# A fused two-layer cross-attention kernel: another order in the tail, and users of a transposed batch one slot later

**Profiler page.** How to read it: one execution, slowest core, us unless ns; L and a number is a source line. 1 busy time by engine, 2 the same in 40 slices (tenths; PEclk the granted TensorE clock), 3 DMA queues, 4 the chain that set the end, 5 groups by cost and what they waited for, 6 DMA issues and landing times.

```text
span 496.8 us, 7499 instructions
## 1 busy us (share of the span) xinstructions
PE 444.3 (89%) x2687; PEld 204.6 (41%) x2687; DVE 324.8 (65%) x594; ACT 302.9 (61%) x591; POOL 132.1 (27%) x217
## 2 busy tenths in 40 slices
PE   5689898999988999899999998989899979798887
PEld 4324232233322233232232333445355646466665
DVE  5567768777797779868677766776769566314300
ACT  2113476778774786777676658667668558766031
POOL 6205530325354326322225412412210110100100
PEclk9878899999997999999899999999999999999789
DMA  6881266126221251532502228432031200000000
GB/s 229 233 244 37 83 158 141 55 57 132 80 86 34 64 97 37 149 102 65 156 9 86 64 76 265 150 91 79 7 101 35 79 12 1 3 21 1 0 21 22
DMA packets 35290, 41.78 MB, mean 84 GB/s; under 512 B 4016, under 2 KB 30356, under 8 KB 34164
## 3 DMA queue, kind: packets, MB, share of 16 engines
q1 hardware_dynamic: 33052, 39.95, 28.9%
q10 hardware_dynamic: 2200, 1.33, 0.9%
HBM read 25.38 MB, written 15.60 MB: 82 GB/s over the span
## 4 chain that ended last, share of the span: by engine, by line
PE 68%; ACT 10%; DVE 10%; issue 5%; DMA 5%; SPq 1%; ACTq 0%; DVEq 0%
PE sc L1135 12%; PE outp L1187 9%; PE st L1155 6%; PE misc L1218 5%; PE outp L1190 5%; PE misc L1292 5%; PE misc L1300 5%; DVE mx L872 5%; PE st L1161 4%; ACT pt L1001 4%; PE misc L1211 3%; PE misc L1240 3%; PE misc L1205 3%; PE misc L1265 3%; DMA wk<-in_Wk 2%
## 5 line engine op out<-in xcount | busy, mean ns | idle before, releaser
L872 DVE TENSOR_REDUCE mx<-sc 128x1 f32<-128x512 f32 x384 | 246.7, 685 | 102.9 <-PE sc L1135 102.6
L1001 ACT ACTIVATE pt<-st 128x512 f32<-128x512 f32 x256 | 146.5, 601 | 73.7 <-PE st L1155 72.7
L1001 ACT ACTIVATE pt<-st,kmcol 128x512 f32<-128x512 f32 x128 | 86.2, 691 | 49.3 <-PE st L1161 48.7
L1135 PE MATMUL sc<-stack 48*128 48x512 bf16 (+1 forms) x320 | 106.3, 396 | 5.5 <-DVE mx L872 4.8
L1155 PE MATMUL st<-stack 51*128 51x512 bf16 x256 | 89.0, 392 | 5.5 <-ACT pt L1001 4.3
L1187 PE MATMUL outp<-pt,vs 128*9 128x512 f32 x512 | 69.2, 613 | 0.0
L1135 PEld LDWEIGHTS sc<-stack 48*128 48x128 bf16 (+1 forms) x320 | 22.5, 95 | 81.4 <-DVE mx L872 62.1
L786 POOL CAST mparts<-mx 128x16 bf16<-128x16 f32 x24 | 5.1, 214 | 180.2 <-DVE mx L872 179.8
L1218 PE MATMUL misc<-cxT,wk 128*128 128x256 f32 x96 | 31.6, 457 | 6.4 <-DMA wk<-in_Wk 6.4
L1292 PE MATMUL misc<-fT,wmlp 128*128 128x256 f32 x128 | 33.1, 397 | 3.8 <-ACT fT L1053 3.8
L1190 PE MATMUL outp<-pt,vs 128*17 128x256 f32 x512 | 35.3, 390 | 0.0
(11 more groups left out here) (93 smaller groups left out, 492.8 us busy)
## 6 DMA issues: line engine op xcount, KB each, us to landing
kd<-parts SPq DMA_DIRECT2D x48, 128.0 KB
qd<-parts SPq DMA_DIRECT2D x45, 128.0 KB
ks<-kd SPq DMA_DIRECT2D x4, 800.0 KB
stack<-kd SPq DMA_DIRECT2D x4, 800.0 KB
stack<-qd SPq DMA_DIRECT2D x6, 384.0 KB, 7.0
cxT<-in_ctxT SPq DMA_DIRECT2D x4, 512.0 KB, 4.6
wmlp<-in_mask SPq DMA_DIRECT2D x1, 2048.0 KB, 8.3
qs<-qd SPq DMA_DIRECT2D x4, 400.0 KB
```

The lines of the kernel that those rows point to most:

```text
L872: dve.tensor_reduce(mx[:, n % 2, c:c + 1], sc[k % SR][:], AX.X, ALU.max, negate=True).then_inc(s_sr, 1)
L1001: act.activation(pt[:, s % 3, j, :], stb[k % TR][:], ACT.Exp, bias=bias).then_inc(s_ex, 1)
L1135: ins = pe.matmul(sc[k % SR][:], left, right, start=True, stop=not more)
```

**Old kernel.**

| | before |
|---|---|
| median of 3 runs | 495.34 us (494.43 to 495.98) |
| the profiled execution's own time | 498.61 us |
| its span in the trace | 496.8 us |
| mean granted TensorE clock | 0.959 |
| TensorE (PE) busy | 444.3 us, 89% |
| VectorE (DVE) busy | 324.8 us, 65% |
| ScalarE (ACT) busy | 302.9 us, 61% |
| GpSimd (POOL) busy | 132.1 us, 27% |
| TensorE's share of the chain that ended last | 68% |

**Computes.**

```python
# layer 0: 32 query heads on 8 key heads of width 8; layer 1: 16 heads of width 16
x = layernorm(attention0(x, ctx, mask) @ Wo + bo + x) * gamma + beta
h = attention1(layernorm(x) * ln1_w + ln1_b, ctx, keymask) @ cproj_w + cproj_b + x
y = layernorm(h) * ln2_w + ln2_b
y = gelu(y @ fc_w + fc_b, approximate=True)      # tanh form, inner width 1024
return h + y @ proj_w + proj_b
```

**Modification.**

- The last unit's transposes `o` fall due two slots earlier, the last batch's `a1` one slot after them; in the last batch `a1` waits for `f2` of the batch before instead of `f3`, `w1` for that `f3`, and moments, centring, `y2` and `f` follow `w1` at shorter distances.
- In the other batches users of a transposed batch (`w0`, `q1`, `w1`, `f`) stand two slots behind it instead of one.
- A first-MLP product later than slot 413 uses ScalarE's gelu, whatever its batch; only the others are counted in the tanh path. `p` of a batch may follow such an `f3` after one slot instead of five.
- In VectorE's program the outputs of `p0` and `p1` come behind moments and centring of the same slot; in GpSimd's, the inverse deviation comes ahead of the biased residual.
- The last batch's transposed attention output goes into the gelu buffer `u` instead of `fT`.
- A split on GpSimd that would meet a norm step moves one slot behind it.

```diff
+BY_TANH = SLOTS + LB - 3
...
-    small += [(EVACUATE[n] + 3, "o", n) for n in range(len(UNITS))]
+    small += [(EVACUATE[n] + (3 if n < len(UNITS) - 1 else 1), "o", n) for n in range(len(UNITS))]
...
-                 "a0": lambda: [(("o", last[0]), 2)] + ([(("q1", b - 1), 0)] if b else []), "w0": lambda: [(("a0", b), 1)],
-                 "y1": ..., "q1": lambda: [(("y1", b), 1)],
-                 "a1": lambda: [(("o", last[1]), 2), (("f3", b - 1) if b else ("q1", B - 1), 0)], "w1": lambda: [(("a1", b), 1)],
-                 "y2": lambda: [(("w1", b), NORM_AT + 3)], "f": lambda: [(("y2", b), 1)] + ...
-                 "p": lambda: [(("f3", b), 1 if b == B - 1 else GELU_AT[1] + 2)] + ...
+                 "a0": lambda: [(("o", last[0]), 2)] + ([(("q1", b - 1), 0)] if b else []), "w0": lambda: [(("a0", b), 2)],
+                 "y1": ..., "q1": lambda: [(("y1", b), 2)],
+                 "a1": lambda: [(("o", last[1]), 2 - (b == B - 1)), (("f2" if b == B - 1 else "f3", b - 1) if b else ("q1", B - 1), 0)], "w1": lambda: [(("a1", b), 2)] + ([(("f3", b - 1), 0)] if b == B - 1 else []),
+                 "y2": lambda: [(("w1", b), NORM_AT + 2 if b < B - 1 else 1)], "f": lambda: [(("y2", b), 2 if b < B - 1 else 1)] + ...
+                 "p": lambda: [(("f3", b), 1 if used[f"f3", b] > BY_TANH else GELU_AT[1] + 2) if ("f3", b) in used else (("f3", b), 0)] + ...
...
-        bank_free[bank_of[op]] = used[op] + 2 + (...)
+        bank_free[bank_of[op]] = used[op] + (1 if op[0] in ("f0", "f1", "f2", "f3") else 2) + (...)
...
 def split_at(i):
-    return at if at < 0 else at + FULL_AT + 1 if at % UNIT_SLOTS <= 5 else UNIT_SLOTS * -(-at // UNIT_SLOTS)
+    if at < 0:
+        return at
+    t = at + FULL_AT + 1 if at % UNIT_SLOTS <= 5 else UNIT_SLOTS * -(-at // UNIT_SLOTS)
+    for c in sorted(f(AT["w0", b]) for b in range(B) for f in (affine_at, centre_at)):
+        if t - 1 <= c <= t + 4:
+            t = c + 1
+    return t
...
-                   **{(2, b): AT["w1", b] + 1 for b in range(B)}}
+                   **{(2, b): AT["w1", b] + (b < B - 1) for b in range(B)}}
-                  **{(2, b): AT["w1", b] + NORM_AT for b in range(B)}}
+                  **{(2, b): AT["w1", b] + (NORM_AT if b < B - 1 else 1) for b in range(B)}}
...
 # GpSimd: inv_std(b, i) of a slot now ahead of the slot's w1 residual
 # VectorE: the block for p0 and p1 now behind the blocks for MOMENTS and CENTRE
 # VectorE and ScalarE, tanh path:
-                    if b < B - 1:
+                    if (n, b) in TANHS:
...
 # ScalarE
-                        freed(act.copy(fT[:].rearrange("p c q -> p (c q)"), m[:]), n, b)
+                        if n == "a1" and b == B - 1:
+                            await_(act, s_g, len(TANHS))
+                            freed(act.copy(u[:, 0, :], m[:]), n, b)
+                        else:
+                            freed(act.copy(fT[:].rearrange("p c q -> p (c q)"), m[:]), n, b)
...
-                            if b == B - 1:
+                            if (n, b) not in TANHS:
                                 ins = act.activation(o, x, ACT.Gelu_apprx_tanh, bias=c1("fcb", 2 * i + k))
...
 # TensorE
-                    ins = to_model(m, wo0 if n == "w0" else wc1, a)
+                    of = u[:, 0, :].rearrange("p (c q) -> p c q", c=C) if (n, b) == ("w1", B - 1) else fT
+                    ins = to_model(m, wo0 if n == "w0" else wc1, a, of)
...
-                    if a == 0 and b < B - 1:
-                        pe.wait_ge(s_g, (b + 1) * len(FC))
-                    elif a == 0:
-                        emptied(pe, b, *FC)
+                    if a == 0:
+                        await_(pe, s_g, max((gelus(f, c) for f, c in TANHS if c == b), default=0))
+                        emptied(pe, b, *(f for f in FC if (f, b) not in TANHS))
```

More of the change, by code:

```diff
@@ L146, in ready @@
                  "q0": lambda: [(("k0", b), 0), (("q0", b - 1), 12)], "v": lambda: [(("k0", b), 0)], "k1": lambda: [(("k0", b), 0)],
-                 "a0": lambda: [(("o", last[0]), 2)] + ([(("q1", b - 1), 0)] if b else []), "w0": lambda: [(("a0", b), 1)],
-                 "y1": lambda: [(("w0", b), centre_at(used["w0", b]) - used["w0", b] + 2)] if ("w0", b) in used else [(("w0", b), 0)], "q1": lambda: [(("y1", b), 1)],
-                 "a1": lambda: [(("o", last[1]), 2), (("f3", b - 1) if b else ("q1", B - 1), 0)], "w1": lambda: [(("a1", b), 1)],
-                 "y2": lambda: [(("w1", b), NORM_AT + 3)], "f": lambda: [(("y2", b), 1)] + ([(("p1", b - 1), 0)] if b else []) + [((f"f{i}", b), GELU_AT[1] if i + 2 == int(n[1]) else 0) for i in range(int(n[1]))],
-                 "p": lambda: [(("f3", b), 1 if b == B - 1 else GELU_AT[1] + 2)] + [((f"p{i}", b), 0) for i in range(int(n[1]))], "c0": lambda: []}
+                 "a0": lambda: [(("o", last[0]), 2)] + ([(("q1", b - 1), 0)] if b else []), "w0": lambda: [(("a0", b), 2)],
+                 "y1": lambda: [(("w0", b), centre_at(used["w0", b]) - used["w0", b] + 2)] if ("w0", b) in used else [(("w0", b), 0)], "q1": lambda: [(("y1", b), 2)],
+                 "a1": lambda: [(("o", last[1]), 2 - (b == B - 1)), (("f2" if b == B - 1 else "f3", b - 1) if b else ("q1", B - 1), 0)], "w1": lambda: [(("a1", b), 2)] + ([(("f3", b - 1), 0)] if b == B - 1 else []),
+                 "y2": lambda: [(("w1", b), NORM_AT + 2 if b < B - 1 else 1)], "f": lambda: [(("y2", b), 2 if b < B - 1 else 1)] + ([(("p1", b - 1), 0)] if b else []) + [((f"f{i}", b), GELU_AT[1] if i + 2 == int(n[1]) else 0) for i in range(int(n[1]))],
+                 "p": lambda: [(("f3", b), 1 if used[f"f3", b] > BY_TANH else GELU_AT[1] + 2) if ("f3", b) in used else (("f3", b), 0)] + [((f"p{i}", b), 0) for i in range(int(n[1]))], "c0": lambda: []}
         key = n if n in after else n[:2] if n[:2] in after else n[0]
@@ L185, in finish @@
         used[op] = k + 1 + (done == k)
-        bank_free[bank_of[op]] = used[op] + 2 + (FULL_AT + 1 if op[0][:2] in ("k0", "q0", "k1", "q1") else 2 if op[0] == "o" else 0)
+        bank_free[bank_of[op]] = used[op] + (1 if op[0] in ("f0", "f1", "f2", "f3") else 2) + (FULL_AT + 1 if op[0][:2] in ("k0", "q0", "k1", "q1") else 2 if op[0] == "o" else 0)
     k, cut, done = 0, -SPACING, None
@@ L474, in build @@
         FC = tuple(f"f{i}" for i in range(FT // 2))
+        tanhs = sorted((AT[n, b], n, b) for b in range(B) for n in FC if AT[n, b] <= BY_TANH)
+        TANHS = {(n, b): i for i, (_, n, b) in enumerate(tanhs)}
         def gelus(n, b):
-            return b * len(FC) + int(n[1]) + 1
+            return TANHS[n, b] + 1
         def gelu_pair(i):
@@ L820, in _ @@
                         clamp(b)
+                for i, b in norms_at(MOMENTS, k):
+                    inv_std(b, i)
                 for n, b in ops_at(k):
@@ L825, in _ @@
                                            ALU.add).then_inc(s_h1r, 1)
-                for i, b in norms_at(MOMENTS, k):
-                    inv_std(b, i)
                 for b in (b for i, b in norms_at(CENTRE, k) if i == 0):
@@ L939, in _ @@
                         freed(dve.tensor_tensor(flat(h1[:]), m[:], flat(res[:, b]), ALU.add), n, b)
[L940 to L945, removed]
                 for n, b in ops_at(t - GELU_AT[1], FC):
-                    if b < B - 1:
+                    if (n, b) in TANHS:
                         i = int(n[1])
-                        x, w = gelu_pair(i), u[:, i % 2, :]
+                        x, w = gelu_pair(i), u[:, TANHS[n, b] % 2, :]
                         dve.wait_ge(s_gt, gelus(n, b))
@@ L975, in _ @@
                         centre(b, 2, h1).then_inc(s_z, 1)
+                for n, b in ops_at(t, ("p0", "p1")):
+                    m = full(dve, n, b)
+                    q = int(n[1])
+                    dve.wait_ge(s_h1r, b + 1)
+                    await_(dve, s_out, 16 * QT * b)
+                    freed(dve.tensor_tensor(y[:, q, :], m[:, 0:D], res[:, b, q, :], ALU.add), n, b)
         @block.scalar
@@ L1105, in _ @@
                 for n, b in ops_at(t - GELU_AT[0], FC):
-                    if b < B - 1:
-                        i = int(n[1])
+                    if (n, b) in TANHS:
+                        i = TANHS[n, b] % 2
                         act.wait_ge(s_gu, gelus(n, b))
-                        act.activation(u[:, i % 2, :], u[:, i % 2, :], ACT.Tanh, scale=GELU_SCALE).then_inc(s_gt, 1)
+                        act.activation(u[:, i, :], u[:, i, :], ACT.Tanh, scale=GELU_SCALE).then_inc(s_gt, 1)
         @block.tensor
@@ L1200, in turn, with to_model @@
                 return ins
-            def to_model(m, w, a):
+            def to_model(m, w, a, of):
                 t, c = divmod(a, C)
-                return pe.matmul(m[:, t * D:(t + 1) * D], fT[:, c, t * P:(t + 1) * P], w[:, c, :],
+                return pe.matmul(m[:, t * D:(t + 1) * D], of[:, c, t * P:(t + 1) * P], w[:, c, :],
                                  start=c == 0, stop=c == C - 1)
```

**Estimate beforehand.** TensorE was taken to set the pace until the last attention slots, then one dependent tail of 40.1 us. Gains of 4.5 (tail idle), 3.5 (tail clock) and 1.5 us (users) sum to 9.5, giving 486.0 us, range 482.0 to 491.0.

**Outcome.** New time over old: 0.9685, so faster.

The changed kernel takes 479.4 us, median of 4 runs (478.42 to 480.39), against 494.88 us for the kernel before in the same timing (494.16 to 495.98). The ratio is 0.9685, 95% interval 0.9657 to 0.9714: 15.5 us faster, outside the stated range. Timed again on another chip it gave 479.03 us and a ratio of 0.9670 (0.9622 to 0.9719). The ratios leave disturbed runs out and are not the quotients of the medians beside them.

What follows compares the result with a forecast made beforehand.

Steps and rivals of the forecast that it cites:

- Direction: Whole kernel: faster by over 0.3% at chance 0.90, within 0.3% at 0.05, slower at 0.05.
- Users two slots back give 1.5 us before the tail, because the exponentials bind too: Ahead of the tail: later users remove part of TensorE's waits for transposed batches, counted as 1.5 us since exponentials bind there.
- The tail gives 4.5 us of idle time and 3.5 us of clock: Behind the last value product: independent products fill waits, regaining 4.5 of 6.0 us idle and 3.5 of 4.6 us clock loss.
- products do not bound the tail yet: Tail: with independent products moved into the waits, products were claimed to bound it; 4.5 of 6.0 us idle to come back.
- the old batch's second products would cover moments and affine step: Tail: the old batch's two second MLP products were to fill TensorE's waits for moments and affine step; no separate size.
- The moved split is a risk: Split moved behind the affine chain: could push a layer-1 read one unit later, a 15 us stall; slower end 0.05.
- The way to a slower end, a layer-1 read one unit later: Layer 1: a moved split delays a read, a 15 us TensorE stall less the 9.5 gives about 501 us; slower 0.05.
- The table load may cost 0.5 to 1 us on ScalarE: Tail: the table load moves ahead of the transposes and may cost 0.5 to 1 us on ScalarE, within the tail's gain.

**Why the prediction was right in direction and short by 6 us.**

The main cause of the measured outcome is the spacing of the users: dense products placed two slots instead of one behind the batch that ScalarE copies for them. With that part alone, which also frees a PSUM bank one slot earlier, the kernel took 483.64 us, ratio 0.9744 (0.9665 to 0.9824), 10.3 us by the medians (493.96 before) and 12.6 by the ratio, of 15.5 us for the whole. The new tail alone made the kernel 0.5% slower (ratio 1.0050, 1.0014 to 1.0086). The moved splits alone (GpSimd's cutting of queries or keys into bf16 parts, one slot behind a norm step) made it 0.7% faster (0.9929, 0.9884 to 0.9973).

Stretches below are bounded by output copies, ScalarE's copies of a unit's attention output; layer 1 runs from the copy of unit 15 to that of unit 23, the last, and the tail from there to the end.

- **Direction: right**, and at 0.9685 far clear of the bound. The predicted time was 486.0 us, 482.0 to 491.0; measured 479.4. The sum forecast a gain of 9.5 us; it was 15.5.
- **"Users two slots back give 1.5 us before the tail, because the exponentials bind too": wrong, and the term that failed most.** It was mis-sized in three ways. Waits of TensorE for transposed batches in layer 1 came to 6.5 us, not the 2.6 us counted from the first MLP product alone: the output projections (2.6 us) and the query projection (1.3 us) wait in the same way and were left out. All six waits went. Nor did the exponentials take them back: TensorE's waits for them were 2.2 us before and 2.1 after the whole change, and one wait of 1.1 us is new. With this part alone TensorE's idle time in layer 1 fell from 15.4 to 10.9 us and the stretch from 154.79 to 147.00 us; most of the remainder is 11 matmuls that moved on into the tail. And the term left out the tail, where the same part fills a wait (next point). The page of before already said who binds: in layer 1 ScalarE's exponentials waited 48.7 us for TensorE's shifted scores, so there a standstill of TensorE held up the kernel.
- **"The tail gives 4.5 us of idle time and 3.5 us of clock": near in its sum, wrong in its parts and its cause.** Behind the last output copy 41.88 us became 36.73 us with 10 matmuls more, which take about 10 x 0.22 us; 5.2 + 2.2 = 7.4 us against 8.0 forecast. TensorE's idle time gave 2.9 us of it (9.65 to 6.77 us), not 4.5, so products do not bound the tail yet: the centring still made it wait, and new waits for gelu came. The clock gave the other 4.5, some of it by chance: the same old tail took 40.28 us in the kernel with the splits alone, with the last batch's first MLP product at 7.14 instead of 8.83 us, and against that the gain is 5.8 us. Moreover, a tail of 38.97 us came with the users' spacing alone, whose later slots leave a first MLP product to cover the normalisation. The step that failed is that the old batch's second products would cover moments and affine step by the tail's own rules. With the users in their old slots they ran ahead of the projection, TensorE then stood 4.74 us, and the tail took 42.28 us. One more condition, these products behind the projection, brought it to 35.99 us and the kernel to 489.69 us (0.9896, 0.9843 to 0.9948). On top of users and splits the new tail gives 2.2 us by the traces and 4.5 us by the medians (483.55 to 479.03); which is right stays open.
- **"The moved split is a risk": wrong in sign.** It was given a chance of harm and no gain. In the kernel before, GpSimd's split and residual ran beside VectorE's centring in layer 0, which took 3.22 us instead of 0.73; the row maxima came late, TensorE stood 2.25 us and ran at a granted clock of 0.50 behind it. With the splits moved the stretch between the output copies of units 5 and 6 fell from 18.91 to 15.16 us; with them quite clear of the centring, to 13.98. Part of that is the clock's: with the old splits the stretch took 17.8 us in two other executions. The trace had the sign: the centring's longest single operation took 2.5 us against a median of 0.41. What the splits add to the total beside the users was not measurable.
- **The way to a slower end, a layer-1 read one unit later, did not happen.** By both programs every such read stands in the same slot. TensorE's wait for those loads is 0.6 us before and 0.4 us after.
- **"The table load may cost 0.5 to 1 us on ScalarE": no cost is seen.** It took 1.28 us before and after; in the new tail it ended at 441.05 us, ahead of the last output copy at 441.86.

In the profiled executions the three places add up to 2.6 to 3.75 us (layer 0), about 5 us (idle time of layer 1) and 5.8 to 7.4 us (the tail), 13 to 16 us, against 15.5 by the medians; the spread is the clock's. The two profiled spans differ by more, 18.2 us: the profiled execution of before was 3.7 us above the median of 494.88, and held stretches at a lower clock that do not belong to the change.

**What to carry to other kernels.**

Where an engine sets the pace, list all its waits of one kind before pricing a change to the spacing, and ask whom the other engine waits for: if its own idle time ends with the first engine, the first sets the pace, and most of the waits come back (here 4.5 of 6.5 us). A tail's gain depends on which independent work is still unfinished when the tail begins, so a change of spacing far ahead of it can be worth more than a new order in it, and a new order alone can run its filler (the products meant to cover a wait) too early. Look at the longest instance of a short operation, not at its mean: one centring of 2.5 us among 0.41 us ones was the sign of a stall that ended on TensorE.

**What the runs showed of the hardware that was not expected.**

VectorE's centring, two 128x256 fp32 operations with a scalar per partition, took 0.73 us with no long GpSimd operation beside it, 1.99 us with one that started with it, and 3.22 us beside several. Singly, an operation that takes 0.41 us alone lasted 0.76 us beside a GpSimd cast of 0.60 us, 1.32 us beside an operation of 1.15, and 2.55 us beside two of 1.15 and 1.26 in a row: each time it ended 0.15 us after GpSimd's. In the tail of the changed kernel the two took 1.59 us beside GpSimd's residual of 1.26 us. The 384 row maxima, which VectorE reads from PSUM, took 0.656 to 0.694 us throughout, and so were never held.

The Trainium skill's page "SBUF — State Buffer", section "Who interferes with whom", has such a lock: VectorE in a two-port mode, which `tensor_scalar` can enter, and GpSimd share a pair of ports, the one that starts first keeps it for its whole instruction, and reductions are not concerned. These runs agree that VectorE waits for whole GpSimd instructions, by 0.41, 1.32 and 2.55 us, and on the row maxima, which never stretched. Which engine keeps the ports they do not settle: VectorE's held operations are recorded as starting 9 and 14 ns ahead of GpSimd's, and VectorE waited all the same.

The granted clock fell to its lower level, 1.2 of 2.4 GHz, at different places in different executions with the same order of instructions: the stretch from the output copy of unit 11 to that of unit 12 took 14.01, 15.55 or 16.44 us, at a mean granted clock of 1.00, 0.89 or 0.79. Gains of 1 to 2 us are therefore seen in the stretch where they arise before they are seen in the total.
